# First attention's rounds: the attention product ahead of the quantised tokens' transpose, the mask counts at the round's end

### Which function is being tuned?

```python
x = x + tanh(g_xattn[0]) * xattn0(layernorm(x), ctx, W, b)
#   softmax((x W + b) ctx^T) ctx: one head of width 128, 1601 keys
x = x + tanh(g_ffn[0]) * ffn0(layernorm(x))
#   per token: x_dq = round(x * 127 / max|x|) / (127 / max|x|); ternary weights; plus a bias
x = x + tanh(g_xattn[1]) * xattn1(layernorm(x), ctx, mask)
#   16 heads of width 8, 1601 keys; where(mask, -1e9, scores), softmax, out projection
x = x + tanh(g_ffn[1]) * moe(layernorm(x))
#   8 experts, two for each token, hidden width 688, capacity 64
```

### What does the change do?

On TensorE the first nine tiles of the product go ahead of the quantised tokens' transpose, three follow it, and the last stands behind the linear layer. The second half's scores go ahead of the next tokens' transpose, and the projection moves between the two halves of the probabilities' transposes. The mask counts move from the product's start to the end of the third round. ScalarE and VectorE take their steps in an order that answers to it: on ScalarE two of the three copies of probabilities go ahead of the projection's copy; on VectorE the normalisation of batch b-2 goes ahead of the copy of the next tokens. The store of the mask row and the units of the ramp move too.

```diff
@@ -452,10 +452,10 @@
             load_tiles(1, 1)
             round_(0, 0, True, False, False, False, True)
             round_(1, 1, True, True, False, True, True)
+            round_(2, 0, True, True, False, True, True)
+            round_(3, 1, True, True, True, True, True)
             sp.wait_ge(maskrow_ready, 1)
             sp.dma_start(maskrow_dram, maskrow[:, :]).then_inc(maskrow_saved, 16)
-            round_(2, 0, True, True, False, True, True)
-            round_(3, 1, True, True, True, True, True)
             with sp.Fori(2, B // 2 - 1) as i:
                 for p in range(2):
                     round_(2 * i + p, p, True, True, True, True, True)
@@ -741,9 +741,9 @@
             act.wait_ge(first_loaded, 16)
             nc.scalar.activation(gates[:, :], gates_in, ACT.Tanh).then_inc(gates_ready, 1)
 
-            def drain_probs(b, q, bb, late):
-
-                for c in range(3):
+            def drain_probs(b, q, bb, late, first=0, end=3):
+
+                for c in range(first, end):
                     fill, filled, drained, bank_ = ((fills_A, TA_filled, TA_drained, TA), (fills_B, TB_filled, TB_drained, TB))[c % 2]
                     act.wait_ge(filled, fill(bb, 2 * late + c // 2 + c % 2) + 1)
                     lo, hi = TCH[c]
@@ -790,12 +790,14 @@
                     softmax(b, 0)
                 if not known or 1 <= b < B + 1:
                     drain_O(b - 1)
+                if not known or b < B:
+                    if not known or b >= 1:
+                        act.wait_ge(O_filled, b)
+                    drain_probs(b, 0, b, 1, 0, 2)
                 if not known or b < B - 1:
                     drain_proj(b + 1, 1 - p)
                 if not known or b < B:
-                    if not known or b >= 1:
-                        act.wait_ge(O_filled, b)
-                    drain_probs(b, 0, b, 1)
+                    drain_probs(b, 0, b, 1, 2, 3)
                     softmax(b, 1)
                     keys(b)
 
@@ -1133,8 +1135,6 @@
                         nc.vector.memset(kaug_words[k], ONES).then_inc(consts2_ready, 1)
                 if prev:
                     drain_rest(b - 1, 1, b, 0)
-                if known and b == 2:
-                    count_masks()
                 if prev2:
                     drain_xq(b - 2)
                 if nxt and not (known and b == 0):
@@ -1142,17 +1142,15 @@
                 if prev2:
                     linear(b - 2)
                     moments_c(b - 2)
+                if prev2:
+                    normalise_c(b - 2)
                 if nxt:
                     drain_xnT(b + 1)
                 if known and b == B - 1:
                     set_flag()
-                if prev2:
-                    normalise_c(b - 2)
                 if known and b == 1:
                     check(0)
                     check(1)
-                if known and b == 2:
-                    check_counts()
                 if cur:
                     maximum(b, 1)
                 if known and b == 0:
@@ -1165,6 +1163,8 @@
                     drain_rest(b, 0, b, 1)
                 if prev2:
                     drain_xnC(b - 2)
+                if known and b == 2:
+                    count_masks()
                 if prev:
                     moments(b - 1)
                 if cur:
@@ -1174,6 +1174,8 @@
                 if known and b == 1:
                     check(2)
                     check(3)
+                if known and b == 2:
+                    check_counts()
 
             dve.wait_ge(gates_ready, 1)
             dve.wait_ge(rstd_ready, 1)
@@ -1211,18 +1213,17 @@
                     maximum2(ramp, 0, ramp.k)
 
             drain_rest(B - 1, 1, B, 0)
-            units(2)
+            units(3)
             drain_xq(B - 2)
             units(1)
             linear(B - 2)
             moments_c(B - 2)
-            units(1)
+            units(2)
             normalise_c(B - 2)
-            units(1)
             gate(B - 1)
             residual1(B - 1)
             moments(B - 1)
-            units(1)
+            units(2)
             drain_xnC(B - 2)
             units(2)
             quantise(B - 1)
@@ -1235,7 +1236,7 @@
             normalise_c(B - 1)
             units(2)
             drain_xnC(B - 1)
-            units(QT * H - 15)
+            units(QT * H - 17)
             split_max(ramp, 0)
             for u in range(EARLY):
                 maximum2(ramp, 1, u)
@@ -1519,10 +1520,11 @@
                 if not (isinstance(b, int) and fills_B(b, k) == 0):
                     pe.wait_ge(TB_drained, fills_B(b, k))
 
-            def transposes(b, q, bb, late):
-
-                pe.wait_ge(exp_done, 2 * b + (q + 1))
-                for c in range(4):
+            def transposes(b, q, bb, late, first=0, end=4):
+
+                if first == 0:
+                    pe.wait_ge(exp_done, 2 * b + (q + 1))
+                for c in range(first, end):
                     bank_, filled = ((TA, TA_filled), (TB, TB_filled))[c % 2]
                     (free_A, free_B)[c % 2](bb, 2 * late + c // 2 + c % 2)
                     for n, t in enumerate(range(*TCH[c])):
@@ -1609,40 +1611,45 @@
                 if prev:
                     transposes(b - 1, 1, b, 0)
                 if known and b == 2:
-                    pe.wait_ge(x1_ready, 1)
-                    count_masks()
+                    pe.wait_ge(ternT_ready, 1)
+                if prev:
+                    product(b - 1, 1 - p, 0, 9)
                 if prev2:
                     quantised_T(b - 2)
-                if known and b == 2:
-                    pe.wait_ge(ternT_ready, 1)
-                    pe.wait_ge(cnt_read, 1)
                 if prev:
-                    product(b - 1, 1 - p, 0, KT // 2)
+                    product(b - 1, 1 - p, 9, 12)
                 if prev2:
                     linear(b - 2)
                 if prev:
-                    product(b - 1, 1 - p, KT // 2, KT)
+                    product(b - 1, 1 - p, 12, KT)
+                if cur:
+                    scores(b, 1, p)
                 if nxt:
                     tokens_T(b + 1)
                 if known and b == B - 1:
                     pe.wait_ge(bad_ready, 1)
                     pe.wait_ge(y_read, B - 2)
                     nc.tensor.matmul(M_ps[0:1, 0:3], ones_col[:, :], bad[:, :], start=True, stop=True).then_inc(bad_filled, 1)
-                if cur:
-                    scores(b, 1, p)
-                if nxt:
-                    project(b + 1)
                 if prev:
                     back_O(b - 1)
                 if cur:
-                    transposes(b, 0, b, 1)
+                    transposes(b, 0, b, 1, 0, 2)
+                if nxt:
+                    project(b + 1)
+                if cur:
+                    transposes(b, 0, b, 1, 2, 4)
                 if prev2:
                     tokens_c(b - 2)
                 if cur:
                     if known and b == 0:
                         pe.wait_ge(rest_loaded, 16)
+                    if known and b == 2:
+                        pe.wait_ge(x1_ready, 2)
+                        count_masks()
                     keys(b, p)
                     values(b, p)
+                    if known and b == 2:
+                        pe.wait_ge(cnt_read, 1)
 
             pe.wait_ge(ident_ready, 2)
             pe.wait_ge(first_loaded, 16)
@@ -1687,11 +1694,16 @@
             pe.wait_ge(consts2_ready, 6)
             transposes(B - 1, 1, B, 0)
             units(2)
+            product(B - 1, 1, 0, 3)
+            units(1)
+            product(B - 1, 1, 3, 6)
+            units(1)
+            product(B - 1, 1, 6, 9)
             quantised_T(B - 2)
-            product(B - 1, 1, 0, KT // 2)
+            product(B - 1, 1, 9, 12)
+            linear(B - 2)
             units(1)
-            linear(B - 2)
-            product(B - 1, 1, KT // 2, KT)
+            product(B - 1, 1, 12, KT)
             units(2)
             back_O(B - 1)
             units(2)
@@ -1706,7 +1718,7 @@
             tokens_c(B - 1)
             units(2)
             queries(B - 1)
-            units(QT * H - 17)
+            units(QT * H - 19)
             maxT(ramp, 0)
             for u in range(EARLY):
                 scores2(ramp, 1, 1, u)
```

### What does the profiler show before the change?

One profiled execution on the slowest core, in us unless ns is written; L12 is line 12 of the kernel. 1 busy time (PEld: TensorE's weight loads), 2 busy tenths in 40 slices (PEclk: granted clock), 3 DMA queues, 4 the chain that ended last, 5 costly groups with the idle time before them and its releaser, 6 DMA issues.

```text
span 691.8 us, 9371 instructions
## 1 busy us (share of the span) xinstructions
PE 572.4 (83%) x2922; PEld 292.2 (42%) x2950; DVE 417.9 (60%) x949; ACT 261.7 (38%) x389; POOL 126.3 (18%) x180
## 2 busy tenths in 40 slices
PE   3687879778987579999999999966346899999988
PEld 1364646555665223333333333235223444444456
DVE  1678577677566887787787786025689322222223
ACT  1332223233323006666666766842013422222211
POOL 1245063254234320000000000014203000000021
PEclk9998889999998758999999999995559999999999
DMA  7082124325611001121121120300000011122002
GB/s 286 6 317 83 51 83 128 101 83 165 180 59 59 23 26 32 32 62 31 33 62 30 31 61 1 130 1 1 0 1 0 0 64 65 64 67 104 20 0 62
DMA packets 31011, 45.03 MB, mean 65 GB/s; under 512 B 3064, under 2 KB 27264, under 8 KB 29824
## 3 DMA queue, kind: packets, MB, share of 16 engines
q1 hardware_dynamic: 30256, 40.76, 18.4%
q10 hardware_dynamic: 720, 3.83, 1.5%
HBM read 35.26 MB, written 9.12 MB: 64 GB/s over the span
## 4 chain that ended last, share of the span: by engine, by line
PE 38%; issue 25%; DVE 22%; DMA 6%; ACT 4%; SPq 3%; POOL 2%; DVEq 0%; POOLq 0%; ACTq 0%
PE PS L1545 8%; PE PS L1793 6%; PE PS L1778 5%; PE PS L1671 5%; PE PS L1510 3%; DVE low L1194 3%; DMA high<-mask_rows 3%; PE PS L1999 2%; ACT high L852 2%; DMA high<-in_mask_head_dram 2%; DVE high L1017 2%; DVE qscale L1023 2%; ACT low L750 1%; PE PS L1803 1%; DVE high L1026 1%
## 5 line engine op out<-in xcount | busy, mean ns | idle before, releaser
L1194 DVE TENSOR_REDUCE low<-PS 128x1 f32<-128x400 f32 x256 | 139.8, 569 | 31.4 <-PE PS L1671 28.6
L852 ACT ACTIVATE high<-PS 100x1024 f32<-100x1024 f32 x128 | 124.9, 1024 | 36.7 <-PE PS L1778 36.7
L1671 PE MATMUL PS<-high 125*128 125x400 bf16 x256 | 89.4, 358 | 11.4 <-DVE low L1194 6.5
L1793 PE MATMUL PS<-high 100*32 100x256 f32 x1024 | 81.0, 390 | 0.9 <-ACT low L842 0.6
L1454 DVE TENSOR_TENSOR high<-PS,high 128x512 f32<-128x512 f32 x40 | 27.7, 692 | 77.2 <-PE PS L1958 77.2
L1778 PE MATMUL PS<-high 128*128 128x512 bf16 x228 | 71.5, 385 | 3.3 <-ACT high L852 1.2
L1545 PE MATMUL PS<-low 128*128 128x256 f32 (+1 forms) x208 | 62.0, 464 | 4.9 <-DVE cnt L1105 4.9
L1671 PEld LDWEIGHTS PS<-high 125*128 125x128 bf16 x256 | 25.3, 99 | 74.7 <-DVE low L1194 35.8
L1545 PEld LDWEIGHTS PS<-low 128*128 128x128 f32 (+1 forms) x208 | 48.1, 238 | 13.5 <-issue 5.0
L1510 PE MATMUL PS<-low 128*128 128x512 f32 (+1 forms) x128 | 52.5, 556 | 1.4 <-ACT low L758 0.8
L915 ACT ACTIVATE high<-PS 128x512 f32<-128x512 f32 x40 | 23.9, 597 | 69.3 <-PE PS L1954 69.2
(11 more groups left out here) (212 smaller groups left out, 757.7 us busy)
## 6 DMA issues: line engine op xcount, KB each, us to landing
low<-in_experts_dram SPq DMA_DIRECT2D x8, 1080.0 KB, 5.0
low<-in_ctx_tiles_dram SPq DMA_DIRECT2D x8, 832.0 KB, 5.4
low<-in_ctx_cols_dram SPq DMA_DIRECT2D x8, 800.5 KB, 4.7
high<-k_parts SPq DMA_DIRECT2D x32, 150.0 KB
high<-q_parts SPq DMA_DIRECT2D x32, 96.0 KB
high<-in_mask_head_dram ACTq DMA_DIRECT2D x1, 2400.0 KB, 12.9
k_parts<-high SPq DMA_DIRECT2D x8, 300.0 KB, 2.4
k_parts<-high SPq DMA_DIRECT2D x8, 200.0 KB, 2.6
```

The lines of the kernel that those rows point to most:

```text
L852: nc.scalar.activation(probs8[0:TP, h % 8, :], ST[h % 2][0:TP, :], ACT.Exp).then_inc(P_ready, 1)
L1194: nc.vector.tensor_reduce(nm[p][:, at:at + 1], ring.bank(k)[:, 0:TAIL], AX.X, ALU.max, negate=True).then_inc(ring_drained, 1)
L1671: nc.tensor.matmul(claim(ring)[:, 0:TAIL], qaug[p][0:RN, pair, r, 128 * q:128 * q + 128], kaug[p][0:RN, pair, :], start=True, stop=True).t ...
L1793: last = nc.tensor.matmul(PV[32 * j:32 * j + 32, :], vaug[p][:, t, h, :], probs8[0:TP, slot, at:at + S], start=t == 0, stop=t == 3)
```

### What were the times without the change?

| what | value |
|---|---|
| time, median of 3 runs | 692.02 us (687.92 to 694.41) |
| the profiled execution | 693.53 us, span 691.8 us |
| PE busy | 572.4 us (83%) |
| DVE busy | 417.9 us (60%) |
| ACT busy | 261.7 us (38%) |
| POOL busy | 126.3 us (18%) |
| mean granted TensorE clock | 0.908 of full speed |

### Did it help?

The edit saved 2.8% of the run time.

The changed kernel takes 672.75 us (median of 4 runs, 670.48 to 674.11) where the kernel before, beside it, took 692.72 us: a ratio of 0.972, 95% interval 0.966 to 0.978. The profiled execution has a span of 671.0 us against 691.8 us. The forecast was 677 us.

What follows compares the result with a forecast made beforehand. TensorE was taken as busiest but not full (20.42 of 23.39 us), its floor falling to 18.7 and the round to 20.5 us. Five rounds' 14.5 us plus 2 for counts, less 1.5 at the seam: 692 - 15 = 677 us, range 667 to 687.

Steps and rivals of the forecast that it cites:

- Wait and pace per round: Quantised tokens' transpose and product tiles behind it, steady rounds: wait disappears, tiles speed up, together 3.5 us per round.
- the slow six tiles: Product's first six of 13 tiles, right after the hole: 4.50 us for 12 passes, to become 2.8, 1.7 us less.
- VectorE's new wait for GpSimd: VectorE waits for GpSimd's reciprocal root, now ahead of the tokens' copy and second maximum: about 1 us per round.
- The forecast's way to a slower kernel: VectorE becomes the limit, second maximum late: 2 us lost in each of six rounds, 704 us; slower by over 1%: 0.05.
- The count of rounds: Steady rounds: 2.9 us saved per round, to 20.5 us; for five rounds 14.5 us.
- the counts' wait: Mask counts, third round: wait of 4.9 us goes with their move behind ready work; 2 us kept as gain.
- The seam to the second attention: Passage to the second attention, where VectorE carries the work: about 1.5 us given back.

### Why the forecast came out near, and where it missed

The main cause of the gain is the place of the attention product in TensorE's program. Before, TensorE stood idle ahead of the quantised tokens' transpose (22.4 us in seven waits), and then, behind six of them, ran the first tiles of the product largely at half its clock. With the product's place alone changed in the old kernel's rounds it took 677.1 us, and with it alone undone in the new one's rounds 684.4 us, against 672.75 us with everything and 692.7 to 694.1 us with nothing. The forecast took 15 us off, and 20.0 us came off; most of the difference is the ramp, below.

- **Wait and pace per round.** The forecast put the wait at 1.85 us and the slow six tiles at 1.7 us. The pace held: with TensorE's idle time ahead of the transpose filled by useless matmuls, the same six tiles took 2.81 us in place of 4.50, and the seventh round got 1.68 us shorter. The wait was worth somewhat less than its length: with the product moved there instead, the round got another 1.51 us shorter, and the rest of the change took 0.28 us more. The granted clock of a steady round went from 0.93 to 1.00. Before the change, in the seventh round, it was 1.00 ahead of that idle time (the hole) and 0.50 right behind it (third number from the right; the hole lies in the middle stretch):

```profile
168.50:170.00 1.50, 1.32 (x9) 0.75 (x7) 1.46 (x4) 1.31 (x3) 1.42 (x3) 1.00 0.15 50
170.00:172.00 2.00, 0.20 (x3) 0.21 (x4) 1.93 (x4) 0.14 (x1) 1.43 (x3) 1.00 0.95 295
172.00:174.00 2.00, 2.00 (x7) 1.62 (x6) 2.00 (x4) 0.39 (x1) 0.00 (x0) 0.50 0.64 149
```

The Trainium skill, "TensorE: Matmul & The Clock Gate", Part 1, says that the throttled clock is the default and activity releases it, with half rate and full rate as its two states; the trace agrees, with 0.50 and 1.00 on either side of that hole.
- **VectorE's new wait for GpSimd**, forecast at about 1 us, measured 1.18 us. It did not become the limit: the steady rounds settled at 19.6 to 20.6 us, where 20.5 was forecast. The forecast's way to a slower kernel, in which this wait makes VectorE the limit and delays the second maximum, the exponential and the scores, has a real wait in it, but no loss: it lies inside a round that still got over 3 us shorter.
- **The count of rounds missed.** The forecast took 2.9 us from each of five rounds, 14.5 us. Four rounds, the pipeline's fifth to eighth, gave 14.9 us, and its fourth gave -0.3 us. That 14.5 and 14.9 lie so near each other is luck, as two errors cancel. The saving of a full round was 3.3 to 4.3 us, since the holes of the fifth and sixth round were 3.1 and 3.2 us long and not 1.85. And the fourth round got a wait of 3.4 us in another place and saved nothing, though with the product's place alone changed it went from 27.6 to 22.1 us; the mask counts, below, are what took this back. The transpose in the fifth round before the change, the twelve passes behind it, and the transpose in the sixth:

```profile
123.92 0.28 PE L1561 MATMUL PS<-identb,high 128*128 128x128 bf16 x2 [3.11 <-DVE high L1029]
124.04 4.50 PE L1545 MATMUL PS<-low 128*128 128x256 f32 x12
...
148.69 0.40 PE L1561 MATMUL PS<-identb,high 128*128 128x128 bf16 x2 [3.22 <-DVE high L1029]
```

- **The mask counts missed.** The forecast kept 2 us of the counts' wait, because work would stand ready behind the counts in their new place. The third round did get 3.4 us shorter (2.4 us in another kernel with the same third round), but with the counts alone put back the kernel took 674.2 us, not distinguishable from 672.75: the third round then lost 5.7 us and the fourth got 5.7 us back. The move brought 2.9 us of VectorE's checks to between the end of quantising and the next row maximum, where the exponential and the scores wait for them. What failed is the step that counted the wait's end as a gain without asking where the checks would land.
- **The seam to the second attention missed in sign.** The forecast gave back 1.5 us there, since VectorE carries the work of the ramp, which mixes the pipeline's tail with the second attention's first matmuls. The ramp got 3.1 us shorter, and with its old order alone put back it took 42.0 us in place of 38.4 and the kernel 676.6 us. It held the same wait (3.6 to 4.0 us) and the same slow tiles once more. The forecast had read the seven waits as those of seven rounds; five lay in rounds and two, of 3.95 and 3.63 us, in the ramp, where the change took away the first. The step that failed was to call a stretch VectorE's by its busy share; its start hung on TensorE's order. With 3.1 us won where 1.5 us were to be given back, this step alone makes 4.6 us.
- **What is not put down to the change.** Behind the ramp the profile before has 439.2 us and all six others 440.2 to 441.3 us, whichever part they changed, so the new kernel's 1.7 us more there are not. Nor are the 1.3 us that it gained ahead of the third round: that start ends at 55.5 us in its profile, at 56.8 in the one before, and at 56.0 to 57.2 us in three kernels that have the new start.

What stays open: what exactly the order of copies on ScalarE and VectorE and the exchange of scores and tokens' transpose are worth. Beside the moved product they and all else in the rounds are worth 0.6 us in the four rounds from the fifth to the eighth together (81.1 us with the product moved alone, 80.6 us with everything); without it about 0.35 us in each of the fifth to seventh. They were not tried singly.

### What carries over to other kernels?

A short wait on TensorE in a pipeline of rounds can cost twice, once as itself and once as slow matmuls behind it; so look at the duration of the same matmul before and after each hole, and move work that is ready into it before shortening what it waits for. Where a step is moved off one engine's critical place, read where its partner steps land on the other engines: the counts' checks only changed the round that they delayed. A stretch's busy share does not say whose order it hangs on; its first wait does.

### What did the runs show of the hardware?

- With the product put back behind the transpose, the granted clock fell to half behind a wait of 1.48 us (0.50 from 167.5 to 168.5 us) and stayed at 1.00 behind one of 1.41 us a round later. In the old order with eight useless passes ahead of the wait, it stayed at 1.00 behind waits of 1.38, 1.39 and even 3.06 us:

```profile
98.80 0.28 PE L1569 MATMUL PS<-identb,high 128*128 128x128 bf16 x2 [3.06 <-DVE high L1029]
98.92 2.81 PE L1545 MATMUL PS<-low 128*128 128x256 f32 x12
```

The old kernel's wait of 3.11 us was followed by the same twelve passes in 4.50 us. So the wait's length alone is a poor guide here; the durations of the matmuls after it show what happened.
- Filling such a hole with matmuls whose results nothing reads made the kernel 9.6 us faster, 684.5 against 694.1 us.
- In the fourth, fifth and sixth rounds, before and after the change, VectorE's scaling of a 128 x 2 tile, a step of the quantising, takes 2.52 or 2.53 us, where it takes 0.79 us in the seventh; these are also the rounds with the longest holes before (4.9, 3.1 and 3.2 us against 1.85). In the fourth round of the kernel before it ends at 94.01 us, and GpSimd's clearing of a buffer at 94.00 us:

```profile
91.48 2.53 DVE L1023 TENSOR_SCALAR qscale<-qscale 128x2 f32<-128x2 f32 x1
```

```profile
92.19 1.81 POOL L575 MEMSET high<- 128x2048 f32 x1
```

In the fifth and sixth rounds a clearing by GpSimd also ends with the scaling, 0.03 us ahead of it. The Trainium skill, "SBUF — State Buffer", section "SBUF: two separate sides", says that some VectorE operations need a pair of ports that is shared with GpSimd under an exclusive lock, that whichever starts first gets the pair for the whole instruction, and that the other blocks. The trace agrees as far as the two ends, 0.01 us apart, go; the scaling began 0.71 us ahead of the clearing, while the GpSimd operation before it ran (91.30 to 92.24 us), and no run here moved the clearing away.
